# A fused attention and expert kernel: no products of zeros at the start, and some small loads on other queues

### What does this kernel compute?

```python
x = x + attn(cond(x, itok, W, b, lora_As, lora_Bs), Wq, Wk, Wv, Wo, bo)
x = x + ffn(polyval(coeffs[::-1], x), gate_w, gate_b, w1, b1, w2, b2)

def cond(x, adapter_mapping, W, b, lora_As, lora_Bs):     # x: 8 x 128 x 512
    base_out = jnp.einsum('bti,oi->bto', x, W) + b
    A, Bm = lora_As[adapter_mapping], lora_Bs[adapter_mapping]   # rank 16, one of 32 per row of the batch
    lora_h = jnp.einsum('bti,bir->btr', x, A)
    return base_out + jnp.einsum('btr,bro->bto', lora_h, Bm) * 2.0
```

### What was edited?

The ten products of zeros are taken out, with the semaphore and the memset that fed them. The loads of the two bias rows and the identity go from ScalarE's queue to SyncE's, behind `x_late` and ahead of the adapters. On GpSimd's queue the four loads of angles go from before the adapters to behind them.

```diff
@@ sync
             sp.dma_start(x_late[:].rearrange("p (k n) -> p k n", k=KT), x_T[:, :, C:2 * C]).then_inc(s_x_late, 16)
 
+            for to, src in ((bias_rows[0:KT, :], bias.rearrange("(k p) -> k p", p=P)),
+                            (bias_rows[KT:KT + NE * KT, :], b1.rearrange("e (k p) -> (e k) p", p=P))):
+                sp.dma_start(to, src).then_inc(s_bias_rows, 16)
+            sp.dma_start(ident[:], c_ident).then_inc(s_ident, 16)
+
@@ scalar
             for k in range(KT):
                 act.dma_start(W_sb[:, k * C:(k + 1) * C], W_T[:, k]).then_inc(s_WT[k], 16)
-            for to, src in ((bias_rows[0:KT, :], bias.rearrange("(k p) -> k p", p=P)),
-                            (bias_rows[KT:KT + NE * KT, :], b1.rearrange("e (k p) -> (e k) p", p=P))):
-                act.dma_start(to, src).then_inc(s_bias_rows, 16)
-            act.dma_start(ident[:], c_ident).then_inc(s_ident, 16)
@@ vector
-            dve.memset(u_hl[:, 0:C].bitcast(F32), 0.0).then_inc(s_idle, 1)
             dve.memset(gate_raw[:], 0.0).then_inc(s_prep0, 1)
@@ gpsimd
+            load_adapters(pool, (0, 1, 2, 3))
             for i, src in enumerate((c_cos[:, 0:P], c_sin[:, 0:P], c_cos[:, C:C + P], c_sin[:, C:C + P])):
                 pool.dma_start(angles[:, i * P:(i + 1) * P], src).then_inc(s_angles, 16)
-            load_adapters(pool, (0, 1, 2, 3))
             pool.wait_ge(s_lora[0], 16 * B)
@@ tensor
-
-            pe.wait_ge(s_idle, 1)
-            for i in range(10):
-                pe.matmul(bank(7), u_hl[:, 0:P], u_hl[:, 0:C], start=True, stop=True)
             for k in range(KT):
```

More of the change, by code:

```diff
@@ L292, in adaln_attention_moe @@
         s_bias_rows = sem("s_bias_rows")
-        s_idle, s_lb, s_la_hi, s_la_lo, s_lb_hi, s_lb_lo, s_u_swap = (
-            sem("s_idle"), [sem("s_lb0"), sem("s_lb1")], sem("s_la_hi"), sem("s_la_lo"), sem("s_lb_hi"), sem("s_lb_lo"),
+        s_lb, s_la_hi, s_la_lo, s_lb_hi, s_lb_lo, s_u_swap = (
+            [sem("s_lb0"), sem("s_lb1")], sem("s_la_hi"), sem("s_la_lo"), sem("s_lb_hi"), sem("s_lb_lo"),
             sem("s_u_swap"))
```

### What does the profiler show before the change?

How to read it: one execution, slowest core, us unless ns; L and a number is a source line. 1 busy time by engine, 2 the same in 40 slices (tenths; PEclk the granted TensorE clock), 3 DMA queues, 4 the chain that set the end, 5 groups by cost and what they waited for, 6 DMA issues and landing times.

```text
span 720.7 us, 12216 instructions
## 1 busy us (share of the span) xinstructions
PE 706.1 (98%) x3663; PEld 594.3 (82%) x3663; DVE 416.0 (58%) x974; ACT 458.5 (64%) x1250; POOL 512.9 (71%) x495
## 2 busy tenths in 40 slices
PE   8999999999999999999999999999999989999996
PEld 6788888888888888888888888888878868777884
DVE  4733655555555545555555576777657665897332
ACT  4756566656666676675556657767676745885651
POOL 4788789668777987796567756877798855620776
PEclk9999999999999999999999999999999999999999
DMA  8715012102221332230101211112234131400001
GB/s 256 177 60 183 0 31 69 49 15 59 75 74 44 90 87 74 61 87 31 30 30 30 75 41 32 45 60 75 74 91 144 59 97 66 131 1 1 31 30 59
DMA packets 52177, 49.07 MB, mean 68 GB/s; under 512 B 4418, under 2 KB 38610, under 8 KB 52114
## 3 DMA queue, kind: packets, MB, share of 16 engines
q1 hardware_dynamic: 50850, 46.39, 21.6%
q10 hardware_dynamic: 752, 1.12, 0.5%
q0 software_dynamic: 512, 0.79, 0.4%
HBM read 45.93 MB, written 2.10 MB: 67 GB/s over the span
## 4 chain that ended last, share of the span: by engine, by line
PE 74%; POOL 9%; DVE 6%; ACT 5%; issue 4%; POOLq 1%; DMA 1%; ACTq 1%; DVEq 0%
PE psum L1311 11%; PE psum L1309 11%; PE psum L1310 11%; PE psum L1451 7%; PE psum L1465 7%; PE psum L1464 7%; PE psum L1469 7%; POOL acc L1270 3%; POOL b_sum L1268 2%; PE psum L1487 2%; PE psum L1437 2%; PE psum L1484 2%; PE psum L1485 2%; ACT probs L744 1%; POOL W_lo L1207 1%
## 5 line engine op out<-in xcount | busy, mean ns | idle before, releaser
L744 ACT ACTIVATE probs<-probs,neg_max 128x64 f32<-128x64 f32 (+1 forms) x256 | 92.9, 364 | 134.0 <-DVE neg_max L1084 134.0
L1207 POOL TENSOR_TENSOR W_lo<-raw,W_hi 128x512 fp32r<-128x512 f32 x132 | 171.2, 1319 | 4.8 <-ACT W_hi L578 4.7
L1285 POOL TENSOR_TENSOR probs<-probs,row_inv 128x128 f32<-128x128 f32 (+1 forms) x128 | 62.3, 508 | 129.9 <-DVE row_inv L903 129.9
L1309 PE MATMUL psum<-hT_hi,W_hi 128*128 128x512 f32 x320 | 130.0, 406 | 0.0
L1311 PE MATMUL psum<-hT_hi,W_lo 128*128 128x512 f32 x320 | 125.3, 391 | 0.0
L1310 PE MATMUL psum<-hT_lo,W_hi 128*128 128x512 f32 x320 | 125.1, 391 | 0.0
L1237 POOL TENSOR_TENSOR rot_s<-rot_s,tables 128x512 f32<-128x512 f32 x80 | 103.4, 1293 | 2.7 <-ACT rot_s L620 2.3
L1464 PE MATMUL psum<-W_hi,oT_hi 128*128 128x512 f32 x256 | 101.0, 394 | 2.6 <-DVE acc L1049 2.5
L1465 PE MATMUL psum<-W_lo,oT_hi 128*128 128x512 f32 x256 | 100.1, 391 | 0.0
L1049 DVE TENSOR_TENSOR acc<-psum,acc 128x512 f32<-128x512 f32 x64 | 43.9, 686 | 81.8 <-PE psum L1469 81.8
L578 ACT CAST W_hi<-raw 128x512 fp32r<-128x512 f32 x132 | 78.8, 637 | 16.6 <-DMA raw<-in_L_attn_Wq 6.8
(11 more groups left out here) (219 smaller groups left out, 1494.1 us busy)
## 6 DMA issues: line engine op xcount, KB each, us to landing
raw<-in_L_attn_Wq SPq DMA_DIRECT2D x48, 256.0 KB, 2.8
raw<-in_L_attn_Wo SPq DMA_DIRECT2D x48, 256.0 KB, 2.8
raw<-in_L_ffn_w SPq DMA_DIRECT2D x20, 256.0 KB, 2.8
raw<-in_L_attn_Wk SPq DMA_DIRECT2D x12, 256.0 KB, 2.7
raw<-in_L_attn_Wv SPq DMA_DIRECT2D x12, 256.0 KB, 2.9
acc<-in_x SPq DMA_DIRECT2D x4, 512.0 KB, 5.2
out<-acc SPq DMA_DIRECT2D x8, 256.0 KB, 2.2
b_bc<-in_L_ffn_b SPq DMA_DIRECT2D x2, 768.0 KB, 5.3
```

Of the source, the lines that this page charges most:

```text
L744: ins = act.activation(part, part, ACT.Exp, bias=neg_max[:, col:col + 1], accum_out=row_sum[:, col:col + 1])
L1207: pool.tensor_tensor(packed_view(lo, kind), split_view(raw_of(i), kind), packed_view(hi.bitcast(F32), kind), ALU.subtract).then_inc(s_lo, 1)
L1309: pe.matmul(to, s_h, m_h, start=first and i == 0, stop=False)
```

### What were the times without the change?

| | |
|---|---|
| time, median of 3 runs | 723.17 us (722.77 to 723.37) |
| time of the profiled execution | 722.59 us |
| its span, first to last instruction | 720.7 us |
| granted TensorE clock, mean | 0.998 |
| TensorE busy | 706.1 us (98%) |
| ScalarE busy | 458.5 us (64%) |
| VectorE busy | 416.0 us (58%) |
| GpSimd busy | 512.9 us (71%) |
| bytes moved | 49.07 MB, mean 68 GB/s |
| between 8 and 20 us | 246 to 349 GB/s |

### What happened to the run time?

The edit hardly moved the run time (+0.46%).

The kernel became slower: 727.71 us median of 13 runs (723.09 to 729.31) against 723.30 us of the kernel before (722.30 to 724.03, 13 runs); ratio 1.0046, 95% interval 1.0026 to 1.0065. The times after fall in two groups: five at 723.1 to 724.3 us, eight at 727.6 to 729.3.

A forecast was written before the change was run, and what follows sets the result against it. TensorE, nearly without gaps from 7.11 to about 47 us, was taken to carry any shift to the end. Net +1.0 us at worst, -0.5 with less queueing; taken +0.5: 723.17 + 0.5 = 723.7 us, range 722.3 to 725.4.

The forecast's parts named there:

- Taking out the zeros saves nothing on the path: TensorE's opening: the ten products of zeros (4.64 us) end at 6.24, before the first real product at 7.11; no time saved.
- The first product comes 1.0 us earlier, limited by the first piece of x: TensorE's start: ScalarE's table load about 1.8 us ahead, x's rounding from 5.4 instead of 6.45; 0.5 to 1.0 us won by 20 us.
- The angles land at about 17.7 us, ahead of the late parts of x in VectorE's order: GpSimd's queue: angles go out behind the last adapter load, land at about 17.7 us; VectorE packs them before x's late parts.
- The late parts then take 2.50 us and the split ends at 21.7: VectorE's opening: late parts of x 2.50 us, adapters' split 0.76 us, ending at about 21.7 instead of 19.64.
- The part of the forecast that dealt with lateness: Opening, VectorE and SyncE: later angles and later second adapters both point to adapter products 1.0 us later.
- The second adapters are 1.2 us later on SyncE, and the copy of their B rows gates ScalarE just ahead of the swap of `u`: SyncE's queue: three more issues (1.8 us, less waiting), second adapters about 1.2 us later; B rows' copy gates ScalarE at 22.00.
- The clock: TensorE's clock: if the zeros did hasten the fast clock, the end is nearer 725 us; no separate chance given.

### Why was the prediction wrong?

The main cause of the loss: with the angles loaded behind the adapters, VectorE waits for them until 17.6 us, and its work then falls beside GpSimd's first two subtractions for the weights of the attention (W_lo). The two engines shut each other out. In the traced execution one subtraction of VectorE took 3.25 us instead of 0.69, the adapters' split (VectorE's `lo` part of them, the last thing that their products need) ended 2.5 us later than its own work asked, and TensorE waited 4.08 us. Making GpSimd wait for VectorE, with everything else left, took the kernel from 727.7 to 724.0 us; moving the angles alone, in the kernel before, gave 728.8 us against 723.4.

The prediction was 723.7 us with a range up to 725.4; 727.7 was measured. Step by step:

- **Taking out the zeros saves nothing on the path.** Right in time: the kernel before without them took 722.9 us, ratio 0.9998 (0.9988 to 1.0007). TensorE worked on them while it would have waited for ScalarE anyway.
- **The first product comes 1.0 us earlier, limited by the first piece of x.** Right, within 0.13 us: 6.24 instead of 7.11 us, and the last product of W and the first half of x started at 18.69 instead of 19.71, 1.0 us won, the upper end of what was forecast for that place.
- **The angles land at about 17.7 us, ahead of the late parts of x in VectorE's order.** Right: 17.56.
- **The late parts then take 2.50 us and the split ends at 21.7.** This is the step that failed. 2.50 us was read from a row in which GpSimd was only issuing loads; its first subtraction began at 19.26, just after VectorE had finished those parts at 18.96. The trace before held a small sign: that subtraction, which began beside the end of VectorE's split of the adapters, took 1.54 us, the next one 1.32. Moved by 1.7 us, the same four ran beside it and took 5.05 us, and the split ended at 23.85. With GpSimd's pair held back until the split was done they took 2.49 us at the same late place, and the adapters' products started at 21.38, close to my 21.7. The part of the forecast that dealt with lateness was sound, about 0.6 us of the time (724.0 against 723.4). The other 3.7 us came with a duration that I carried to a place where it didn't hold. Of them 2.5 us are the later start of the adapters' products (23.91 against 21.38); the rest isn't fully accounted for. In the two traced executions, 3.8 us apart, 1.0 us of it came behind 587 us, where the clock stayed down longer.
- **The second adapters are 1.2 us later on SyncE, and the copy of their B rows gates ScalarE just ahead of the swap of `u`.** (`u` is the result of the adapters' products; ScalarE exchanges its two halves of partitions.) The first of these loads was issued 1.4 us later (6.51 against 5.11), the last 1.2 us; but GpSimd could start the copy of their B rows 0.2 us later (18.05 against 17.82) and ScalarE rounded them 0.4 us later. The gate is what eats the gain once the collision is gone: with the angles in their old place TensorE waited 1.37 us for the swap of `u`, and the kernel took 723.5 us, ratio 1.0003. The longer SyncE queue is only part of it. In the kernel before, the rounding of the second B rows ended at 22.62 and the swap began at 22.72, so that even with B rows as early as before the swap could have come 0.1 us earlier, not 1.0.
- **The clock.** I had it only as a chance tied to the zeros, and put a fall behind TensorE's wait at nothing. Behind the idle of 4.08 us the granted clock was 0.50, and sixteen products took 1.45 us longer. It is not the collision's alone: with GpSimd held back it fell too, behind a wait of 2.05 us, and the same products took 1.65 us longer in the traced execution; how often it falls in the others wasn't traced. The traced execution lost 2.0 us more to a second fall at 587 us, behind a wait that every one of the traces has; it fell there in six of the eight traces, also in those without the collision, and not in the kernel before nor in the one without zeros. What decides that is open.

The rule that would have changed the sum stands in the Trainium skill, "SBUF — State Buffer", section "SBUF: two separate sides": VectorE and GpSimd share one pair of ports as an exclusive lock, which a VectorE operation with two inputs in SBUF (against a GpSimd one that reads SBUF), or in a 2-port mode, takes for the whole instruction when it starts first, while the other "fully blocks". The traces agree that one is held: VectorE's subtraction of two SBUF tiles lasted until 0.55 us after GpSimd's pair, and in the kernel with the angles alone moved it was a copy between SBUF tiles that was held (2.66 us for 0.23); whether that copy ran in a 2-port mode no row shows. On who comes first the rows differ from the rule: VectorE's long one begins at 19.33, ahead of GpSimd's at 19.48, and still was the one that waited, through two instructions of GpSimd and not one. That it is this lock and nothing else that joins the two engines, the runs don't show; they show that in the openings traced each is stretched only where they run side by side.

What stays open: why the kernel after runs at 723 to 724 us in 7 of its 23 executions. None of them was traced; their mean granted clock was 0.994 to 0.998, that of the other sixteen 0.990 to 0.996. The kernel before isn't free of such times either: in the last measurement one of its executions took 726.8 us and one 725.0, both with a mean granted clock of 0.992.

### What carries over to other kernels?

Before work is moved in time, look at what the other engines do at its new place, not only at its old one: a duration from a row holds for its neighbours too, and for VectorE and GpSimd on SBUF data the neighbour can cost several times the instruction (here 3.25 us for one of 0.69). A load that nothing urgent waits for is still urgent when an in-order engine waits for it ahead of urgent work; ordering the waits of that engine (here, packing the angles behind the late parts of x) cures it without touching the queues. And if an engine's start is made earlier, find the next wait behind it first: here the B rows took back the whole microsecond.

### What else the runs showed

The zeros could do what they look made for, a fast clock from the first real product on, though only one trace shows it. In the kernel with only the angles moved, the real products followed them after an idle of 0.45 us instead of 0.88, and ran fast from the first: 1.20 us for four, where every other trace had 2.07 or 2.08. That the shorter idle is the reason isn't shown.

```profile
6.62 1.20 PE L1358 MATMUL psum<-xT_hi,WT_hi 128*128 128x512 f32 x4 [0.45 <-ACT xT_hi L539]
```

The granted clock of the profile doesn't show this: it stands at 1.00 from the first microsecond, while the spacing of the products (0.43 us, later 0.23) says half speed until 10.7 us in the kernel before. In the opening the spacing is the thing to read. The Trainium skill, "TensorE: Matmul & The Clock Gate", section "Part 1: The HAM clock gate", states that the number of slow products at the start varies between runs of one kernel. The traces agree: the slow stretch without zeros was 3.6 us in one trace of the kernel after (6.24 to 9.82) and 5.3 us (5.82 to 11.11) in the other.

The clock fell behind idles of 1.82 us (VectorE packing later: 0.50 from 30 to 32 us) and 2.05 us, and stayed at 1.00 behind one of 1.37 us and, near 587 us, behind one of 2.50 in the kernel before and one of 2.68 in the kernel without zeros. A wait of about 2 us on TensorE can thus cost one or two more, and the length of the wait alone doesn't tell whether it will.
